# Another order for GpSimd's gathers and scatters in the blocks of a mixture of experts

**Profile.** One profiled execution on the slowest core, in us unless ns is written; L12 is line 12 of the kernel. 1 busy time (PEld: TensorE's weight loads), 2 busy tenths in 40 slices (PEclk: granted clock), 3 DMA queues, 4 the chain that ended last, 5 costly groups with the idle time before them and its releaser, 6 DMA issues.

```text
span 2687.6 us, 35574 instructions; the slowest of 8 cores (2462.6 to 2687.6 us)
## 1 busy us (share of the span) xinstructions
PE 2091.7 (78%) x12513; PEld 1199.8 (45%) x12513; DVE 1110.9 (41%) x2777; ACT 488.4 (18%) x732; POOL 690.0 (26%) x629
## 2 busy tenths in 40 slices
PE   1498697896978959789973777787887787888787
PEld 1143343343433424334432555555555565556554
DVE  4734353453534534345221333334443344433344
ACT  1130312313123121230301111111111111111110
POOL 0303012130121301313103333333343333433332
PEclk9599898998989979989996888888888898988888
DMA  9199867668687685766526345272637373655232
GB/s 226 38 208 231 218 173 178 183 164 213 173 176 183 162 216 157 171 167 155 193 98 216 100 160 172 79 253 79 211 131 270 102 267 117 234 189 187 79 64 40
DMA packets 97119, 445.77 MB, mean 166 GB/s; under 512 B 31552, under 2 KB 32304, under 8 KB 67888
## 3 DMA queue, kind: packets, MB, share of 16 engines
q0 software_dynamic: 64112, 265.47, 38.2%
q1 hardware_dynamic: 32832, 178.01, 20.7%
HBM read 580.42 MB, written 175.43 MB: 281 GB/s over the span
## 4 chain that ended last, share of the span: by engine, by line
PE 59%; issue 12%; DMA 12%; DVE 9%; DVEq 3%; POOL 2%; SPq 1%; ACT 0%; another core or an unknown queue 0%; POOLq 0%; ACTq 0%
PE FB L461 23%; PE FB L422 12%; PE SB L475 10%; PE FB L402 9%; DMA RING<-scr_ff 5%; DVE ST L586 3%; DMA RING<-w 2%; PE SB L371 2%; POOL X L983 2%; PE TB L314 1%; PE TB L486 1%; DMA XG<-xb_rows,MB 1%; DVE H L565 1%; DMA X<-x 1%; DMA base_rows<-Z,MB 1%
## 5 line engine op out<-in xcount | busy, mean ns | idle before, releaser
L461 PE MATMUL FB<-XT,GUW 128*128 128x256 bf16 x4992 | 680.3, 296 | 234.1 <-issue 223.5
L461 PEld LDWEIGHTS FB<-XT,GUW 128*128 128x128 bf16 x4992 | 522.4, 105 | 393.9 <-issue 294.7
L402 PE MATMUL FB<-H3T,RING 128*128 128x512 bf16 x2048 | 480.0, 395 | 111.1 <-DMA RING<-scr_ff 94.6
L422 PE MATMUL FB<-RING,G 128*128 128x512 bf16 x2048 | 452.6, 381 | 4.5 <-DMA RING<-w 4.5
L402 PEld LDWEIGHTS FB<-H3T,RING 128*128 128x128 bf16 x2048 | 204.9, 101 | 368.8 <-issue 154.0
L858 DVE TENSOR_TENSOR HT<-FB,SG 128x512 bf16<-128x512 f32 x156 | 107.8, 691 | 589.3 <-PE FB L461 275.6
L422 PEld LDWEIGHTS FB<-RING,G 128*128 128x128 bf16 x2048 | 201.0, 99 | 248.2 <-issue 14.0
L475 PE MATMUL SB<-DPW,HT 128*128 128x512 bf16 x1248 | 277.9, 381 | 2.0 <-DVE Z L868 2.0
L550 ACT ACTIVATE SG<-FB 128x512 f32<-128x512 f32 x156 | 93.2, 597 | 966.7 <-PE FB L461 491.9
L540 ACT ACTIVATE G<-FB,VEC 128x512 bf16<-128x512 f32 x256 | 173.9, 690 | 395.4 <-PE FB L402 354.9
L475 PEld LDWEIGHTS SB<-DPW,HT 128*128 128x128 bf16 x1248 | 120.8, 98 | 142.0 <-issue 5.8
(11 more groups left out here) (149 smaller groups left out, 1629.8 us busy)
## 6 DMA issues: line engine op xcount, KB each, us to landing
RING<-scr_ff SPq DMA_DIRECT2D x112, 1024.0 KB, 7.7
scr_gu<-gu POOLq DMA_DIRECT2D x32, 1024.0 KB, 11.7
X<-x SPq DMA_DIRECT2D x32, 512.0 KB, 16.2
RING<-w POOLq DMA_DIRECT2D x16, 1024.0 KB, 22.8
scr_ff<-RING SPq DMA_DIRECT2D x16, 1024.0 KB, 15.9
base_rows<-X SPq DMA_DIRECT2D x32, 512.0 KB, 11.3
scr_dp<-dp POOLq DMA_DIRECT2D x16, 1024.0 KB, 12.5
xb_rows<-H SPq DMA_DIRECT2D x32, 256.0 KB, 3.5
```

The lines of the kernel that those rows point to most:

```text
L402: mm = E.matmul(FB[c][:], W[:, k * 512 + c * 128:k * 512 + (c + 1) * 128], H3T[i % 2][:, k * T:(k + 1) * T], start=(k == 0), stop=(k == KC ...
L422: mm = E.matmul(FB[s][:], G[:, e * T + s * 128:e * T + (s + 1) * 128], W[:, j * 512:(j + 1) * 512], start=(kr == 0 and j == 0), stop=(kr = ...
L461: mm = E.matmul(b[:, f * BLK:(f + 1) * BLK], GUW[r][:, k * GUF + col:k * GUF + col + 128], XT[r][:, k * BLK:(k + 1) * BLK], start=(k == 0) ...
```

**Timings so far.**

| what | before |
|---|---|
| time, median of 3 runs | 2667.34 us (2661.55 to 2863.82) |
| profiled execution, time | 2689.18 us |
| its span, slowest core (7) | 2687.6 us |
| PE busy, core 7 | 2091.7 us (78%) |
| DVE / ACT / POOL busy, core 7 | 1110.9 / 488.4 / 690.0 us |
| granted TensorE clock, cores 0 to 3 / 4 to 7 (median) | 0.917 / 0.890 |
| chain that ended last: PE / issue / DMA | 59% / 12% / 12% |
| gate and up matmuls (L461), core 7 | 4992, 680.3 us busy, idle before them 234.1 us |

**Reference program.**

```python
probs = softmax(h @ router_weight.T)
top_v, top_i = top_k(probs, 2);  top_v = top_v / top_v.sum()
acc = 0
for gu, dp, w in experts:             # w: the row's weight for this expert, 0 if not chosen
    gate, up = split(h @ gu.T, 2)
    acc += w[:, None] * (silu(gate) * up @ dp.T)
x = layernorm(x + acc)
```

**Change tried.** At the start GpSimd issues three table gathers, waits with the first row gather only for what it needs, and issues the second row gather ahead of the first down weights, the first sums ahead of the second gate and up weights. In the loop a pass now carries block j's own scatter: gate and up weights and rows of block j + 2, scatter of block j, down weights of j + 2, table entries of j + 3, sums of j + 1, and only then the results of block j. The helpers and their waits are unchanged.

```diff
-            g_meta(E, 0)
-            g_meta(E, 1)
+            for j in range(3):
+                g_meta(E, j)
+            E.wait_ge(xb_st, 64 * NT)
+            E.wait_ge(p_st[2], 128)
+            g_xg(E, 0)
             E.wait_ge(prep_in, 16 * len(PREP))
-            E.wait_ge(xb_st, 64 * NT)
-            g_xg(E, 0)
             g_guw(E, 0)
+            E.wait_ge(pe_f2, 8 * NT)
+            g_xg(E, 1)
+            g_dpw(E, 0)
             for r in range(3):
                 E.wait_ge(p_st[r], 64 * len(range(r, NT, 3)))
-            E.wait_ge(pe_f2, 8 * NT)
-            g_dpw(E, 0)
+            g_base(E, 0)
             g_guw(E, 1)
+            g_dpw(E, 1)
             for j in range(NB):
-                if j + 1 < NB:
-                    g_dpw(E, j + 1)
-                if j >= 1:
-                    g_acc(E, j - 1)
-                if j + 2 < NB:
-                    g_meta(E, j + 2)
-                if j + 1 < NB:
-                    g_xg(E, j + 1)
-                if j >= 1:
-                    g_out(E, j - 1)
-                g_base(E, j)
                 if j + 2 < NB:
                     g_guw(E, j + 2)
-            g_acc(E, NB - 1)
-            g_out(E, NB - 1)
+                    g_xg(E, j + 2)
+                g_acc(E, j)
+                if j + 2 < NB:
+                    g_dpw(E, j + 2)
+                if j + 3 < NB:
+                    g_meta(E, j + 3)
+                if j + 1 < NB:
+                    g_base(E, j + 1)
+                g_out(E, j)
```

**Outcome.** Change in run time: -6.4%.

| kernel | time, median of 4 runs |
|---|---|
| before | 2707.55 us (2661.55 to 2863.82) |
| changed | 2492.89 us (2479.31 to 2514.15) |

The ratio is 0.936, with a 95% interval of 0.924 to 0.948: faster by 6.4%; it leaves out the two slow executions of the kernel before, 2747.75 and 2863.82 us. In the profiled execution of the kernel before, cores 4 to 7 end last; in all four executions of the changed kernel it is cores 0 to 3.

The account below looks back on a forecast made before the run. The slowest core, core 7, was taken as the bound, its slow issue in gate and up projections hiding the 26 us chain. 2667 less 10, less up to 10, gave about 2650; predicted 2648 us, range 2580 to 2676.

Parts of the forecast that it names:

- the pause stood in place of slow issue: Core 7, two waits for scatter and gather: removing them mostly uncovers slow matmul issue, so at most 5 us gained each.
- the slow issue: Core 7, gate and up projections: TensorE waits 223.5 us for nothing the profile shows; a block takes about 31 us.
- no fixed toll: Case that core 7's slow issue can go: 60 to 90 us gain shows, about 2590 us; chance of faster 0.25.
- The 26 us chain: Cores 0 to 3, block stage: scatter to down projection sets a 26 us period; shortening it gains 60 to 90 us.
- The start: Core 7: second block's rows, queued behind 12 MB of weights, hold TensorE 10.2 us once; issued earlier, 10 us gained.
- The two waits for scatter and gather: Core 7: scatter and gather end last twice, 22.1 and 20.3 us together; at most 5 us gained for each.
- Down weights and sums changing places: In the loop, down weights stand ahead of the gather of sums instead of ahead of the scatter: neutral.

Follow-up runs that it names:

- the first four experiments: Changed kernel with: only rows gathered early, 2617.85 us; only sums fetched before results, 2699.46; row gather put back, 2690.55; results sent next pass, 2457.05.
- the last two: Changed kernel with row gather put back and scatter, sums, results cut to 64 columns, 2606.57 us; changed kernel with two empty gathers per block, 2646.00 us.

**Why the prediction was wrong.**

**The main cause of the outcome.** On one die of the chip TensorE is held during gate and up projections while GpSimd issues indirect transfers in an unbroken run: it goes on with one to a few matmuls at a time, in a stretch that I call a spell, and its granted clock falls on the way. Before, ten issues stood in that run, and a block's gate and up projections took 23.4 us on average on the slowest core; the change moves the row gather and half of the scatter beside the down projection, where they hold nothing, and leaves seven, and they take 16.1 us: 276 us less in 38 blocks, of which down projections gave back some 78 us. Putting only the row gather back gave 2690.55 us, beside 2668.44 us for the kernel before: the whole gain gone, although the sums were still fetched ahead of the results. Adding two issues a block that move no data to the changed kernel gave 2646.00 us (2566.05 to 2749.16; without them 2479.31 to 2514.15), beside 2670.97 us for the kernel before.

**The step that failed: "the pause stood in place of slow issue".** The prediction saw the slow issue on core 7, 223.5 us of it, and took it as a toll of that core which no order of transfers changes; so it counted 10 us at the start and at most 10 us more. It compared two blocks by their length alone, and read one of them wrong: from the end of one down projection to the third group of the next it had 28.7 us in a block that waited for scatter and gather and 31.5 us in the block after it, which took 28.6 us; the two are alike, and the other blocks but the last, without such a wait, took 23.9 to 32.0 us. It did not ask what GpSimd does while TensorE issues slowly. The same trace held the answer: spells begin 7 us into the projections and end 2.6 us after the last issue at the median, and the last block, with four issues in a row instead of seven to ten, has none. It did say that the time would be far lower, about 2590 us, if the slow issue were no fixed toll; that was the case. But it priced that case by what the other die would gain (60 to 90 us) and not by the slow issue itself, and the time was lower still, 2492.89 us.

**The 26 us chain and the quiet die.** Right. On cores 0 to 3, the quiet die, a chain of scatter, gather of sums and multiply-add was said to set a period of 26 us; with it shortened they were to come near TensorE's own 23 us, 60 to 90 us less in all. From the second block on, the quiet die took 992.7 us at the median before and 902.2 us now, 90 us less, and a block 23.2 to 23.5 us instead of 25.6 to 25.9 us. TensorE's waits for the multiply-add (78.2 us on core 0 before) and for gathered rows (38.2 us) became 47.1 us and none on core 7 now. The whole span of the quiet die went from 2489.8 to 2371.0 us, 119 us less, the rest of it ahead of the second block; beside the experiments the kernel before had 2435 to 2457 us there (where the clock of that die was not lowered), and the changed kernel's four executions have 2371 to 2393 us, 42 to 86 us less. This gain alone does not reach the time: with only the sums fetched ahead of the results the quiet die had 2421 us and the time was 2699.46 us.

**The start.** Right: 10 us were predicted from gathering the second block's rows ahead of 12 MB of weights; from the first to the second block's gate and up projections the slowest core took 36.5 us before (1455.2 to 1491.8 us) and 24.5 us now (1460.4 to 1484.9 us), 12 us less.

**The two waits for scatter and gather.** In two places on core 7 the scatter and gather ended last, with 22.1 and 20.3 us, and at most 5 us each were counted as gain. TensorE stood still for 2.0 us there in all; the rest ran beside its projections, so there was no more to gain. The waits did not go either: with the spells shorter the chain shows more often, and the slowest core now waits 59.1 us for the multiply-add in 14 places.

**Down weights and sums changing places.** That the down weights now stand ahead of the gather of sums instead of ahead of the scatter was called neutral. With the rows early, but the down weights still ahead of the scatter and the results ahead of the sums, the die with the spells ended at 2485 to 2522 us in three of five executions, near the 2478 to 2513 us of the changed kernel, and at 2639 and 2662 us in the other two. So the two moves seem to spare the kernel some bad executions, but these runs were made apart from those of the changed kernel, and none parts one move from the other: this stays open.

**What to carry to other kernels.**

An "issue" wait is not a fixed toll: lay the timelines of the other engines, GpSimd's DMA issues above all, beside it, and look for the block in which it is missing. Where GpSimd issues indirect DMAs for a loop, count how many stand in an unbroken run beside dense matmuls (128x256 here), and spread them: some beside another stage, some behind a wait. The die that shows such spells sets the time of an eight-core program, so a kernel is to be tuned by its slower die, even where the quiet one shows another limit.

**What was not expected of the hardware.**

Indirect DMA issues on GpSimd slow TensorE, and two that move no data lengthen the hold: gate and up projections went from 16.1 to 19.6 us. With ten in a row, 11 matmuls took 8.8 us where the next 55 took 7.8 us, at a granted clock that was still 1.00 at first. Only one die shows it strongly in a profile, and it is not drawn anew each time: on one chip (the first four experiments) it was cores 0 to 3 in every profile, on another (the last two) cores 4 to 7, and the spans of the other executions there, the kernel before included, agree. On which chips the kernel before (cores 4 to 7) and the changed one (0 to 3) were first profiled is not on record. Down projections (matmuls of 512 columns, 32 in 7.07 us) were not slowed by the three or four issues beside them, gate and up projections (256 columns, 128 in 14.1 us) were, but mostly with seven to ten: whether the width matters was not tested.

Open: by which path the issues hold TensorE, and what sets one die of a chip apart. In a spell TensorE goes on every 0.8 us (the changed kernel) to 1.7 us (the rows gathered late) at the median, mostly one to four matmuls at a time, as if it got its instructions in small portions; that was not tested. The 16 KB transfers that bring instructions took 1.0 us at the median beside the blocks on core 7 of the kernel before, with spells, and on core 1, without, so their length is not what differs.
